# Six routed rows in three groups of two, two dense rows, zeros in all slots, one-pass transposes

**Profile.** The page is one execution under the profiler, slowest core; times in us unless marked ns, Lnnn a source line. Parts: engine busy times, 40 slices in busy tenths (PEclk is TensorE's granted clock), DMA queues, the critical chain, the costliest instruction groups (busy, mean ns, idle before and its releaser), DMA issues.

```text
span 334.3 us, 5728 instructions
## 1 busy us (share of the span) xinstructions
PE 290.4 (87%) x1793; PEld 232.7 (70%) x1793; DVE 193.1 (58%) x769; ACT 136.7 (41%) x321; POOL 107.9 (32%) x167
## 2 busy tenths in 40 slices
PE   2662889899999999875989999999799999999992
PEld 2341568486779778645778897978688788886772
DVE  3576325542476776674576676777315565845664
ACT  1147804305462452430262675063451525443430
POOL 8024001101104704717211821730005777007730
PEclk9996557559999999965899999999999999999998
DMA  4893000000000100113246666764666487821312
GB/s 103 252 280 116 0 2 1 0 1 0 2 0 26 40 2 24 41 31 111 86 172 237 219 232 216 258 220 171 202 227 212 149 291 250 269 73 39 85 45 83
DMA packets 43315, 39.84 MB, mean 119 GB/s; under 512 B 4819, under 2 KB 34934, under 8 KB 43286
## 3 DMA queue, kind: packets, MB, share of 16 engines
q1 hardware_dynamic: 40498, 34.11, 31.2%
q0 software_dynamic: 2624, 5.31, 5.8%
q10 hardware_dynamic: 164, 0.07, 0.1%
HBM read 11.50 MB, written 10.22 MB: 65 GB/s over the span
## 4 chain that ended last, share of the span: by engine, by line
PE 53%; SPq 19%; DVE 11%; issue 6%; POOL 4%; DMA 4%; ACT 2%; DVEq 0%; POOLq 0%
PE bank L1192 11%; PE bank L1183 10%; PE bank L1264 6%; SPq L553 5%; SPq L557 4%; SPq L555 4%; PE bank L1123 3%; PE bank L1168 2%; PE bank L1219 2%; PE bank L1157 2%; PE bank L1254 2%; POOL yg L657 2%; SPq L522 2%; PE bank L1288 2%; POOL rstd L626 2%
## 5 line engine op out<-in xcount | busy, mean ns | idle before, releaser
L643 POOL DMA_INDIRECT h_slots<-h2k,slot x40 | 39.3, 983 | 71.7 <-DVE slot L1062 61.5
L657 POOL DMA_INDIRECT yg<-y_slots,y_slot x40 | 39.0, 975 | 57.4 <-DMA y_slots<-yb 46.0
L1192 PEld LDWEIGHTS bank<-w_all,hid_d 128*128 128x128 f32 x384 | 45.4, 192 | 8.0 <-issue 5.6
L1192 PE MATMUL bank<-w_all,hid_d 128*128 128x128 f32 x384 | 47.4, 276 | 2.1 <-DVE acc L1039 1.3
L697 ACT ACTIVATE hid_d<-bank,w_all 128x512 f32<-128x512 f32 x48 | 32.3, 691 | 33.4 <-PE bank L1183 30.5
L1183 PE MATMUL bank<-h2d,w_all 128*128 128x512 f32 x96 | 45.8, 600 | 0.0
L1039 DVE SCALAR_TENSOR_TENSOR acc<-bank,gates,acc 128x128 f32<-128x128 f32 x96 | 27.0, 344 | 26.3 <-PE bank L1192 23.3
L686 ACT ACTIVATE hid<-bank,wl 128x128 f32<-128x128 f32 x108 | 29.9, 378 | 24.4 <-PE bank L1157 23.9
L1123 PE MATMUL bank<-qT,kT 64*128 64x384 f32 (+3 forms) x64 | 28.2, 549 | 7.9 <-DVE kT L923 6.7
L1264 PE MATMUL bank<-vz,ew 128*128 128x65 f32 x160 | 25.6, 330 | 9.2 <-DVE ew L906 9.2
L1264 PEld LDWEIGHTS bank<-vz,ew 128*128 128x128 f32 x160 | 24.6, 244 | 11.7 <-DVE ew L906 11.7
(11 more groups left out here) (196 smaller groups left out, 454.6 us busy)
## 6 DMA issues: line engine op xcount, KB each, us to landing
wl<-w_all SPq DMA_DIRECT2D x54, 321.0 KB, 2.8
xl<-h_slots SPq DMA_DIRECT2D x54, 64.0 KB, 1.9
y_slots<-yb SPq DMA_DIRECT2D x12, 256.0 KB, 4.3
x_all<-in_L_attn_x_dram SPq DMA_DIRECT2D x8, 256.0 KB, 5.6
out_dram<-x_all SPq DMA_DIRECT2D x8, 256.0 KB, 2.6
w_all<-in_L_ffn_W_dram SPq DMA_DIRECT2D x1, 1024.0 KB, 7.5
w_all<-in_L_ffn_W_dram SPq DMA_DIRECT2D x2, 512.0 KB, 8.8
h_slots<-zeros SPq DMA_DIRECT2D x16, 64.0 KB, 1.5
```

What stands on the lines that cost most here:

```text
L643: g_.indirect_dma_start(out=h_slots[GROUP_OF[b]], out_offset=bass.IndirectOffsetOnAxis(slot[:, b, i, j:j + 1], 0), in_=h2k[m % 2][:, j, :] ...
L657: g_.indirect_dma_start(out=yg[m % 2][:, j, i, :], out_offset=None, in_=y_slots[GROUP_OF[b]], in_offset=bass.IndirectOffsetOnAxis(y_slot[: ...
L1192: last = t_.matmul(dense_banks(b)[2][:, j * D:(j + 1) * D], hid_d[n % 2][:, u, j * P:(j + 1) * P], w_all[:, e, at:at + D], start=u == 0, s ...
```

**Timings so far.**

| what | value |
|---|---|
| time, median of 3 runs | 337.53 us (334.25 to 339.64) |
| profiled execution: time, span | 336.14 us, 334.3 us |
| TensorE busy | 290.4 us (87%) |
| VectorE, ScalarE, GpSimd busy | 193.1, 136.7, 107.9 us |
| mean granted TensorE clock | 0.904 of full speed |
| DMA rate in the 40 slices of the span | 0 to 291 GB/s, mean 119 |
| chain that ended last | TensorE 53%, SyncE's queue 19%, VectorE 11% |

**Computes.**

```python
x = L0_attn_x                                        # (8, 512, 128)
mod = (silu(c) @ wmod).reshape(8, 6, 1, 128)         # sa, ca, ga, sb, cb, gb: one set per row
h = layernorm(x) * (1 + ca) + sa
# attention: q, k, v (64 wide), gates zi, zf, o from rms-normed h; a scan over the 512 tokens with
# m = max(zf + m, zi); C = f*C + i*(v k^T); n = f*n + i*k; out = h + (o * C q / max(|n q|, 1)) @ Wout
x = x + ga * attention(h)
h = layernorm(x) * (1 + cb) + sb
logits = h @ Wr + br
topk_w, topk_idx = top_k(logits, 2); topk_w = softmax(topk_w)
gate = sum(one_hot(topk_idx, 8) * topk_w[..., None], axis=1)
y = einsum('etf,efh->eth', relu(einsum('th,ehf->etf', h, W1) + b1), W2) + b2   # f = 256
x = x + gb * einsum('te,eth->th', gate, y)
```

**Patch.**

`GROUPS` and `DENSE` make row 6 a routed row; there are three groups of two rows, each of at most 23 blocks, 69 in all instead of 54. The padding is no longer zeroed behind the list: zeros are written into all slots of each group's buffer right behind the loads of the weights, and a group's first scatter waits for them. SyncE's wait for the weights moves to the first block's load. The list of a group (`block_list`) and the slots of its results (`block_places`) become two steps of the table. Norm 0 runs its statistics row by row, on four load semaphores in place of three. The broadcast of `a` is a transpose instead of a matmul. The table `TICK` is new throughout: 1,122 ticks in place of 1,236.

```diff
-    GROUPS = ((1, 2, 3), (4, 5))
-    DENSE = (0, 6, 7)
+    GROUPS = ((1, 2), (3, 4), (5, 6))
+    DENSE = (0, 7)
+    X_SEM = (0, 1, 2, 2, 3, 3, 3, 3)
...
     TICK = dict(
-        T=(611, 664, 703, 728, 755, 781, 831, 861, 885, 929, 978, 1012, 1038, 1071),
-        pv=(155, 233, 356, 444, 567, 653, 783, 848),
-        list=(547, 777),
-        pads=(548, 798),
-        load=(589, 615, 640, 687, 716, 745, 773, 829, 854, 881, 909, 974, 1003, 1029),
-        store=(685, 741, 743, 771, 848, 851, 879, 907, 972, 1001, 1048, 1050, 1094, 1104),
+        load=(436, 464, 492, 522, 559, 597, 618, 652, 682, 716, 748, 776, 801, 829, 861, 891, 919, 949),
+        store=(520, 587, 595, 648, 650, 680, 744, 746, 797, 799, 857, 859, 889, 947, 970, 972, 997, 1007),
+        T=(464, 505, 533, 561, 591, 625, 651, 688, 725, 759, 788, 812, 838, 863, 892, 925, 957, 981),
+        pv=(123, 196, 295, 387, 453, 552, 670, 803),
+        list=(392, 579, 776),
+        places=(490, 722, 932),
...
-            sp.wait_ge(s_w, 16 * (2 + NU))
-            sp.wait_ge(s_lists0, 1)
             sp.wait_ge(s_zero, 1)
             for g in range(NG):
-                sp.dma_start(h_slots[g][E * CAP[g]:SLOTS[g], :].rearrange("(n p) d -> p n d", p=P), zeros[:, :, :].to_broadcast([P, E - 1, D])).then_inc(s_spare, 16)
-
-            def pads(g):
-
-                sp.wait_ge(s_list_p, g + 1)
+
                 for e in range(E):
-                    at = sp.value_load(list_p[0:1, g, e:e + 1])
-                    sp.dma_start(h_slots[g][bass.ds(at, P), :], zeros[:, 0, :]).then_inc(s_pad, 16)
+                    sp.dma_start(h_slots[g][e * CAP[g]:(e + 1) * CAP[g], :].rearrange("(p n) d -> p n d", p=P),
+                                 zeros[:, :, :].to_broadcast([P, CAP[g] // P, D])).then_inc(s_spare[g], 16)
+                sp.dma_start(h_slots[g][E * CAP[g]:SLOTS[g], :].rearrange("(p n) d -> p n d", p=P),
+                             zeros[:, :, :].to_broadcast([P, E - 1, D])).then_inc(s_spare[g], 16)
...
+                        if b == GROUPS[GROUP_OF[b]][0]:
+                            pool.wait_ge(s_spare[GROUP_OF[b]], 16 * (E + 1))
...
-            def norm0(n):
-                b0, b1_ = NORM0[n]
-                for b in range(b0, b1_):
...
+            def norm0(b):
+                dve.wait_ge(s_x[X_SEM[b]], 16 * X_SEM.count(X_SEM[b]))
+                for j in range(NT):
+                    last = v.bn_stats(stats0[:, b, j, :], x_all[:, b, j, :])
...
-                        last = t_.matmul(bD[:, j * P:(j + 1) * P], a_col[:, j:j + 1].to_broadcast([P, P]), ident[:, :], start=True, stop=True)
+                        last = t_.transpose(bD[:, j * P:(j + 1) * P], a_col[:, j:j + 1].to_broadcast([P, P]), ident[:, :])
```

More of the change, by code:

```diff
@@ L107, in adaln_mlstm_moe_kernel @@
[L107 to L116, removed]
@@ L147, in adaln_mlstm_moe_kernel @@
[L147 to L155, removed]
@@ new lines, in adaln_mlstm_moe_kernel @@
+        store=(520, 587, 595, 648, 650, 680, 744, 746, 797, 799, 857, 859, 889, 947, 970, 972, 997, 1007),
+        out=(646, 974, 1009, 1011, 1050, 1079, 1119, 1121),
+        n0p=(27, 72, 324),
+        rest=(169,),
+        rms=(77, 143, 215, 319, 409, 488, 616, 691),
+        rs1=(165, 246, 339, 445, 524, 611, 713, 856),
+        scat=(328, 333, 343, 348, 353, 358, 363, 368, 384, 389, 394, 399, 404, 414, 419, 424, 529, 534, 539, 544, 549, 554,
+            559, 564, 571, 576, 581, 586, 591, 596, 601, 606, 695, 705, 717, 722, 727, 732, 742, 747, 753, 758, 763, 768,
+            773, 778, 783, 788),
@@ new lines, in adaln_mlstm_moe_kernel @@
+        gat=(700, 737, 793, 798, 803, 808, 813, 818, 823, 828, 833, 838, 843, 848, 860, 865, 881, 886, 891, 896, 901, 906,
+            911, 916, 921, 926, 931, 936, 941, 946, 951, 956, 1025, 1030, 1035, 1040, 1045, 1050, 1055, 1060, 1065, 1070,
+            1075, 1080, 1085, 1090, 1095, 1100),
+        hid=(486, 492, 517, 523, 548, 554, 574, 582, 611, 617, 640, 647, 670, 679, 710, 716, 743, 749, 772, 782, 799, 805,
+            829, 835, 850, 857, 879, 885, 913, 919, 942, 948, 968, 975, 991, 997),
@@ new lines, in adaln_mlstm_moe_kernel @@
+        dh=(230, 240, 257, 317, 336, 348, 389, 433, 893, 925, 1001, 1015, 1029, 1042, 1056, 1070),
+        gTe=(209, 954),
+        acc0=(218, 981),
+        n0a=(45, 90, 148, 212, 342, 383, 451, 468),
+        hT=(56, 104, 158, 283, 377, 457, 564, 667),
+        sq=(59, 118, 163, 286, 380, 460, 567, 676),
+        q=(68, 136, 195, 308, 401, 474, 591, 698),
+        hga=(71, 154, 236, 323, 427, 511, 597, 722),
+        th=(87, 161, 266, 357, 430, 529, 653, 755),
+        E=(106, 110, 114, 117, 173, 177, 180, 186, 268, 272, 275, 289, 359, 363, 373, 376, 439, 443, 446, 449, 532, 536, 543,
+            546, 655, 659, 663, 666, 763, 778, 788, 791),
@@ new lines, in adaln_mlstm_moe_kernel @@
+        hhc=(146, 228, 314, 418, 503, 588, 695, 825),
+        h2T=(183, 263, 354, 465, 541, 636, 726, 875),
+        e2=(198, 282, 372, 498, 563, 725, 891, 904),
+        h2k=(279, 369, 482, 560, 650, 740),
+        gain_d=(45, 120, 205, 221),
+        hb=(469, 508, 536, 564, 597, 630, 656, 691, 729, 764, 791, 819, 841, 866, 895, 929, 960, 984),
+        n0s=(54, 59, 65, 92, 105, 127, 263),
+        n0m=(44, 89, 331),
+        k=(72, 139, 211, 315, 404, 471, 594, 686),
+        mse=(76, 142, 214, 318, 407, 487, 613, 689),
@@ new lines, in adaln_mlstm_moe_kernel @@
+        vz=(82, 148, 225, 325, 414, 502, 620, 696),
+        a=(91, 157, 233, 343, 425, 516, 629, 728),
+        scan=(97, 165, 246, 350, 430, 524, 635, 754),
+        far=(102, 170, 260, 355, 435, 529, 645, 759),
+        Pw=(111, 114, 117, 119, 177, 181, 184, 188, 284, 287, 290, 291, 370, 376, 378, 386, 444, 447, 450, 452, 539, 542,
+            547, 550, 660, 663, 666, 668, 767, 797, 800, 802),
+        den=(133, 215, 304, 408, 475, 572, 680, 813),
+        x1=(154, 236, 322, 427, 514, 600, 703, 833),
@@ new lines, in adaln_mlstm_moe_kernel @@
+        st1=(158, 239, 332, 438, 517, 603, 706, 849),
+        ag1=(162, 243, 336, 442, 521, 607, 710, 853),
+        xn1=(173, 251, 344, 453, 532, 616, 718, 861),
+        lgd=(191, 274, 363, 474, 549, 644, 735, 893),
+        mx=(193, 276, 365, 481, 551, 647, 736, 901),
+        ix=(195, 278, 367, 484, 553, 650, 739, 903),
+        oh=(198, 282, 373, 488, 559, 653, 742, 928),
+        g0=(200, 348, 544, 762, 836, 858, 921, 938),
+        gates=(202, 943),
+        da=(256, 270, 311, 338, 359, 387, 421, 457, 986, 1011, 1025, 1039, 1053, 1067, 1081, 1095),
@@ new lines, in adaln_mlstm_moe_kernel @@
+        pick=(292, 380, 497, 567, 669, 749),
+        list=(392, 579, 776),
+        places=(490, 722, 932),
+        comb=(773, 856, 869, 872, 898, 906, 909, 914, 922, 925, 970, 973, 991, 996, 999, 1044, 1058, 1060, 1063, 1072, 1085,
+            1092, 1106, 1112),
+        yb=(511, 556, 592, 610, 639, 675, 713, 732, 770, 795, 823, 847, 878, 912, 940, 967, 994, 1004),
+        fill=(),
+        more_fill=(),
+        gain_p=(109, 173),
+        T=(464, 505, 533, 561, 591, 625, 651, 688, 725, 759, 788, 812, 838, 863, 892, 925, 957, 981),
@@ new lines, in adaln_mlstm_moe_kernel @@
+        up=(482, 485, 512, 516, 540, 547, 570, 573, 606, 610, 635, 644, 663, 666, 705, 709, 733, 738, 767, 771, 794, 798,
+            824, 832, 846, 849, 875, 878, 908, 911, 937, 941, 964, 967, 987, 990),
+        dn=(494, 502, 525, 534, 566, 578, 596, 599, 618, 628, 653, 657, 695, 702, 718, 726, 749, 755, 779, 790, 815, 819,
+            840, 844, 865, 869, 894, 897, 927, 931, 953, 958, 975, 982, 998, 1001),
+        du=(216, 235, 252, 288, 331, 340, 379, 428, 882, 901, 944, 1010, 1024, 1038, 1052, 1066),
@@ new lines, in adaln_mlstm_moe_kernel @@
+        dd=(246, 261, 279, 325, 351, 370, 407, 442, 915, 1003, 1017, 1031, 1045, 1059, 1073, 1086),
+        gT=(206, 951),
+        b2p=(212, 971),
+        xT=(51, 99, 155, 244, 368, 435, 523, 659),
+        qk=(59, 131, 190, 303, 396, 466, 584, 679),
+        ms=(71, 138, 208, 313, 402, 475, 603, 685),
+        V=(66, 135, 194, 309, 399, 473, 588, 682),
+        V3=(75, 144, 211, 316, 405, 480, 613, 694),
+        S13=(77, 145, 226, 321, 417, 489, 621, 712),
+        F=(87, 153, 230, 338, 421, 510, 626, 716),
@@ new lines, in adaln_mlstm_moe_kernel @@
+        S0=(102, 170, 273, 363, 439, 529, 648, 762),
+        abc=(92, 158, 242, 347, 427, 519, 632, 748),
+        S2=(95, 160, 268, 361, 437, 521, 643, 761),
+        pv=(123, 196, 295, 387, 453, 552, 670, 803),
+        hgaT=(141, 223, 307, 414, 498, 581, 690, 813),
+        hhT=(143, 225, 311, 415, 500, 582, 692, 822),
+        proj=(149, 232, 317, 422, 507, 592, 698, 828),
+        x2T=(180, 259, 349, 462, 538, 633, 723, 872),
+        lg=(187, 270, 357, 469, 544, 639, 730, 888),
+        h2=(277, 366, 479, 551, 646, 737),
@@ L190, in adaln_mlstm_moe_kernel @@
+        rank=(286, 377, 492, 564, 661, 745),
+        cnt=(386, 577, 774),
     )
@@ L348, in adaln_mlstm_moe_kernel @@
         s_w = sem("s_w")
```

(108 more changed lines are left out.)

92 lines of the change are left out of this document (13 added, 79 removed).

**Effect.** The kernel now needs 9.1% less time.

The changed kernel takes 308.80 us (median of 4 runs, 303.86 to 315.35) against 338.58 us (median of 4, 334.25 to 339.65); the ratio is 0.909, with a 95% interval of 0.882 to 0.937. The profiled execution of after was the longest of its four, 315.35 us with a span of 313.5 us, 6.5 us above the median; its idle time may be larger than that of a median run.

A forecast was written before the change was run, and what follows sets the result against it. The prediction took TensorE to bound the kernel, busy 290.4 of 334.3 us. Its terms, -33 + 18 + 2 - 5 = -18 us, gave about 316 us of span with idle time unchanged; it forecast 315 us, range 302 to 328.

The forecast's parts named there:

- an earlier start: Attention stage: a first group of two rows lets the blocks start earlier and fills some holes, 2 to 4 us.
- routing row 6 takes 31 + 2 us off TensorE: TensorE: one dense row goes, 31.1 us plus about 2 of gates; 15 more blocks add 17.8, ranking and transposes about 2.
- the one-pass transposes: TensorE's a-broadcast: 10.7 us of fp32 matmuls in two records each become one transpose each, saving about 5 us.
- the idle time of TensorE stays at 44 us: TensorE over the whole kernel: if its idle time, now 44 us, stays, the end comes at about 316 us of span.
- keeps up with 69 loads: SyncE's queue: it must issue 69 block loads, not 54, with more time as the first list is ready a row sooner.
- The miss: Block loads at 2.3 us each take 157 us from 125 us on; with 49 us after, about 332 us, no measurable gain.
- zeros are written into all slots: Group buffers: 15.5 MB of zeros take about 62 us from about 30 us on, before most scatters.
- a serial tail of sixteen gathers: Kernel's end: last store, sixteen gathers about 1.2 us apart and a mix, some 30 us behind the last block, limit the gain.

**Why the prediction was right, and which of its terms were off.**

The forecast was 315 us with a range of 302 to 328; 308.8 us lies inside. The direction was right, but its sum put 2 to 4 us on an earlier start that was worth 15 or more, and 5 us on transposes of which nothing can be seen. That the forecast came within about 6 us of the measured time is in part luck.

The measured gain of 29.8 us has two main causes of similar size. The first is the new order of the front, by which we mean the work up to row 1's value products and the norms and constants that stood among it. Put alone into the kernel before, it took the time to 322.6 us against 343.6 (ratio 0.948), and with the old front put back the changed kernel took 324.0 us in place of 308.8. The second is the routing of row 6: with row 6 dense again the changed kernel took 323.2 us. By the medians that is 15.2 and 14.4 us; by the ratios to before, whose intervals are about 3% wide to each side, some 17 to 19 us and 15. The rest of the change (three groups, the zeros, the transposes) shows no net gain: the front alone gives 322.6 us, and all but the routed row 6 gives 323.2 us.

**Step: routing row 6 takes 31 + 2 us off TensorE and puts 18 + 2 back, net 13 us.** The net came out near, 14.4 us. The dense lines fell by 30.2 us as forecast. A block cost 88.0 / 69 = 1.275 us of TensorE and not 1.19, so the blocks added 23.8 us. The median of the records of one block line stayed at 275 ns, but some took up to 553, and the granted clock behind 180 us was 0.93 where it had been 0.99; this points to stretches at the lower clock as the extra. With row 6 dense again, which puts back one dense row and takes off 8 blocks, TensorE was busy 20.5 us longer and the kernel took 14.4 us more; the rest filled idle time.

**Step: the one-pass transposes save 5 us.** TensorE's time in the lines of this broadcast fell from 10.7 to 5.5 us, but with the fp32 matmul back the kernel took 308.81 us against 308.80 (ratios to before 0.917 and 0.909). The term was too large: what is left of it is 0 to 3 us and not clear of the noise. The prediction took busy time saved for time saved. That the saving went into idle time of the block stage behind it is likely but not shown, for TensorE's clock rose 13 us sooner in the profiled run with the matmul back.

**Step: the idle time of TensorE stays at 44 us, less 2 to 4 us for an earlier start.** This is the term that failed. The total, 42.6 us, looks as forecast, but it is another idle time: up to 180 us it fell from 32.7 to 14.3 us, and behind 180 us it rose from 11.2 to 28.3 us. The prediction gave its 2 to 4 us to a smaller first group and had no term for the order of the front. It named the diff's norm and order nowhere, though the chain of waits of before shows VectorE on the norms of rows 4 to 7 and GpSimd's power over them, 7.2 us in all, ahead of row 0's keys. Row 0's scores start at 20.8 us in place of 31.1, and row 2's value products at 84.4 in place of 101.0.

Inside the front the one wait that was tested alone is not the cause. Moving the norm of rows 4 to 7 alone brought row 0's value products forward by 3.7 us, left 1.2 us of that at row 2 and gave no gain at the end (ratio 1.009), as ScalarE's norms of rows 1 to 3 became the wait. The order was tested only as this one batch and as a whole: norms by row, late batches and constants behind row 0, gain rows later. Which of the other parts are needed stays open.

TensorE's clock changes along with the order. In the traces, equal value products take 4.4 to 4.5 us at its lower level, 1.2 GHz, and 2.3 to 2.5 us at 2.4 GHz. In the kernel before those of rows 0, 1 and 4 ran low, in the profiled run after only those of row 0. In the kernel before the granted clock is 0.78 over the hole of 6.7 us ahead of row 0's scores and 0.50 from 31 to 46 us. The Trainium skill (TensorE: Matmul & The Clock Gate, "What's actually happening") has the low state as the default that activity releases; the trace after agrees in that durations halve at about 46.5 us, while TensorE runs almost without a gap, as it had done since about 18 us.

The profiled runs speak for idle time, and not for the clock, as what the front gained. The new front alone left TensorE's busy time as it was (290.2 us against 290.4, the same matmuls) and took away 9.3 us of idle time; putting the old front back into the changed kernel added 13.1 us of idle time and no busy time. The clock is worth something too: between two profiled runs that differ in the broadcast alone, the one whose clock rose 13 us sooner was 4.4 us ahead at row 2. How the 15 us divide in a median run stays open, as no run moved the clock alone: matmuls put into the holes did not raise it for good (346.3 us, one of four runs 334.1, against a median of 338.5 us).

**Step: SyncE, whose queue loads the blocks, keeps up with 69 loads; if it held to 2.3 us a block, they would take 157 us and the gain would be gone.** It kept up, just. The loads took 148.4 us, 2.15 us a block, from 122.7 us on. The miss did not happen because that is 8.6 us less than 157, what follows the last load shrank from 49.3 to 42.4 us, and the first load came 2.3 us before the 125 us assumed. But SyncE's queue is 37% of the chain, and with one weight transfer for up to four blocks (all with the first block's expert, so the result is another) the kernel took 300.9 us. So the queue took back about 6 to 8 us.

**Step: zeros are written into all slots from about 30 us on, for 62 us, ahead of most scatters.** Nothing shows that they cost time, though their times were others. They began at 52.3 us, because the zero tile is among the constants that moved back (with the old front put back they began at 22.1 us); they ran at 345 to 347 GB/s and were done near 100 us. No scatter's wait is put down to them. No run leaves them out.

**Step: a serial tail of sixteen gathers, 1.2 us apart, limits the end.** The spacing was right, 1.26 us (the rows cited for it show only the 0.94 us that one takes). But from 281.7 to 304.4 us the chain that ended last runs over row 7's dense matmuls and their waits, and no gather stands in it; the last gather started at 304.3 us, beside the last of them. So in this run the tail was not a cost of its own.

**What to carry to other kernels.**

Read the start of the pipeline as closely as the steady state: work for later rows that stands ahead of the first row on a helper engine delays everything behind it, and moving one such batch can be worthless while the whole new order is worth 5% (ratio 0.948). When an engine's busy time is the sum, ask in which stretch the saved time lies and what bounds the stretch behind it; here 5 us saved on TensorE could not be seen in the time, and the queue that issues transfers became the next bound. Count the issues (about 2.15 us of SyncE's queue for each block here), and merge them where a set can share one, which here would need blocks of one expert side by side. The Trainium skill (DMA: Bandwidth & Descriptors, "Rules for kernel authors") says that several issuing engines share the same transfer engines, and that spreading issues only saves the sequencer's time; that time is what the chain shows here, though no run here spread them.

**What the runs showed of the hardware.**

- The granted clock of a stretch did not tell TensorE's speed in the front. Between 31 and 46 us the kernel after shows a granted clock of 1.00, yet its value products took 4.37 us at 32.88 us, where the same instructions take 2.34 us later. The kernel before shows 0.50 there and takes 4.53 us. The same holds from 15 to 24 us, where both kernels show 1.00 and one pair of equal instructions takes 1.12 us before and 2.08 us after (lines below). The durations of equal instructions are the better witness.
- The moment at which the clock rose differed between kernels with nearly the same front: about 46.5 us in the profiled run of after, and before row 0's value products at 33.6 us (2.34 us) with only the broadcast changed. With row 6 dense again and the transposes kept, it rose within those products (3.04 us at 33 us), so the broadcast need not be the reason.
- The time of one kernel went with its granted clock. Over 30 runs of the kernel before, the mean granted clock lay between 0.918 and 0.867 and the time between 332.6 and 350.1 us, about 3.3 us more for each 0.01 less.
- Writing zeros from one small tile ran at 345 to 347 GB/s over five slices, 39 us, above every slice of the kernel before (291 GB/s at most). TensorE stayed busy for 24.09 and 24.43 us of the stretches from 50 to 75 and 75 to 100 us meanwhile.
- In the kernel before with filling matmuls added, one matmul of a constant 128 x 128 tile in the hole at 24 us took 0.24 us (2.62 us for 11) and one of the same at 41 us 0.55 us (1.65 us for 3): the clock was up at 24 us and had fallen when the scores began at 31.2 us (2.04 us, against 1.13 later), behind 4.3 us without a matmul.

The two lines for 15 to 24 us, the kernel before first:

```profile
18.46 1.12 PE L1219 MATMUL bank<-hT,wqk 128*128 128x512 f32 x2 [0.87 <-ACT hT L716]
15.35 2.08 PE L1232 MATMUL bank<-hT,wqk 128*128 128x512 f32 x2 [0.87 <-ACT hT L708]
```
